# One VectorE instruction in place of three for the equality matrix of an edge group, in a two-layer graph network kernel

## The chip, the cores and the metric

The kernel runs on one core of a Trainium2 chip. The metric is the time on the device in microseconds (us); lower is better. The kernel before took 1492.21 us (median of 3 runs, 1490.57 to 1494.2).

The engines are TensorE (PE, with its weight loads as PEld), VectorE (DVE), ScalarE (ACT), GpSimd (POOL) and SyncE (SP), which issues plain DMAs. Indirect DMAs (gathers and scatters by a column of row numbers) are issued by GpSimd here. Everything is in float32.

## The reference, cut to what matters

There are 50000 nodes with 128 features and 12500 edges, sorted by `dst`. Two graph layers follow one another, each with a residual and a layer norm:

```python
edge_index = jnp.stack([src, dst])
x = _layernorm(x + _L0_gnn_ref(x, edge_index, W1, b1, W2, b2, Wout, bout))
x = _layernorm(x + _L1_gnn_ref(x, edge_index, edge_attr_128, V1, c1, V2, c2, eps))

def _L0_gnn_ref(x, edge_index, ...):          # self loops are added to the edges
    x1 = relu(mean_of_neighbours(x)  @ W1 + b1)   # segment_sum(x[col], row) / degree
    x2 = relu(mean_of_neighbours(x1) @ W2 + b2)
    return concatenate([x1, x2], -1) @ Wout + bout

def _L1_gnn_ref(x, edge_index, edge_attr, ...):
    msg = relu(x[src] + edge_attr)
    agg = segment_sum(msg, dst)
    h = (1 + eps) * x + agg
    return relu(h @ V1 + c1) @ V2 + c2
```

What matters for the change: rows of edges that share a target node have to be summed before they are added to a table in memory. For that the kernel makes a 0/1 matrix that says which edges of a group have the same target.

## The kernel before

The edges are cut into 33 groups (`G`) of 384: `W` = 3 columns of `P` = 128. The nodes are cut into 98 dense groups of 512. Three edge phases run one after another, each over the 33 edge groups, and a last phase runs over the dense groups:

- **Phase 0** (about 176 to 475 us in the profile): sums of `x` by `src`, added to the table `C` (`sums_a_a` in the profile). 46 dense groups of the first layer run beside it.
- **Phase 1** (475 to 830 us): the same for the first hidden layer `x1` of the edges' nodes. It first gathers the sums of phase 0. The other dense groups run beside it.
- **Phase 2** (830 to 1150 us): the nodes at the edges are finished (second hidden layer, norm), written to the table `Y`, and messages are summed by `dst` and added to the table `A2`. No dense group runs here.
- **Last phase** (to 1490 us): the second layer on all nodes. Its start waits for the last edge results.

For each edge group and phase VectorE makes the matrix `S` (`equal`, L927 to L935): `S[p, c, q]` is 1 where row number q of the group (`rb`, the same 384 numbers on each partition) equals row number p of column c (`raw`). `S` has a ring of R = 5 buffers, as have `rb`, `V` and `U`. `count_earlier` (L937) reads `S` on VectorE in phases 0 and 2 to find the first edge of each node. TensorE multiplies `S` with the rows (`sum_equal`, L1227), ScalarE copies the sums to `U`, or to `x_src` in phase 2 (`copy_sums`), and GpSimd then adds the rows to the table in memory, three indirect DMAs for a group (`add_rows`, L559 to L567, and `add_messages`).

GpSimd's queue is written out by hand. In phase 0 it is for each group three adds to `C` (L566) and two or three gathers of `x` (L534). In phase 1 it is three adds (L566) and three gathers of sums (`gather_a0`, L542). In phase 2 it is three gathers (`gather_sums`, L550), three writes to `Y` (`put_y`, L625), and at some groups three adds to `A2` (L575). The adds of a group wait until those of the group before have landed in memory (`added`), and for ScalarE's copy (`aU`).

VectorE's queue is also written by hand, step by step. In phases 0 and 1 `equal` for the next group stands between two operations of a dense group: after `add_c2` (L903) and `add_bout` (L895), both with two inputs in SBUF, and ahead of `residual` (L857), with one input in PSUM. In phase 2 it stands between `message` (L1086) and `residual_e` (L1102). `equal` waits for the load of `rb` and for TensorE's sums of an earlier group. Its last instruction raises `dS`, for which TensorE, SyncE (the next `rb`) and `count_earlier` wait.

Of the kernel before, what the change touches and what calls it, by code (L numbers as in the profile page):

```python
# [23 lines left out]
ALU = mybir.AluOpType  # L24
# [5 lines left out]
W = 3  # L30
# [58 lines left out]
def wait(eng, sem, value):  # L89

    if not (isinstance(value, int) and value == 0):
        eng.wait_ge(sem, value)


def gnn(nc, x, src, dst, edge_attr, w1, b1, w2, b2, wout, bout, v1, c1, v2, c2, eps, out):
    N, D = x.shape
    E = src.shape[0]
    P = 128
# [53 lines left out]
    with ctx:  # L152
        def sb(name, shape, dt=F32):
            return ctx.enter_context(nc.sbuf_tensor(name, shape, dt))

        def ring(name, shape, dt=F32, slots=R):
            return [sb(f"{name}{i}", shape, dt) for i in range(slots)]
# [24 lines left out]
        raw = [sb(f"raw{n}", [P, T]) for n in range(2)]  # L182
# [19 lines left out]
        S = ring("S", [P, W, W * P])  # L202
        rb = ring("rb", [P, W * P])
# [619 lines left out]
        def _(dve):  # L823
            v = nc.vector
# [102 lines left out]
            def equal(ph, d, presums):  # L927

                which = 1 if ph == 2 else 0
                wait(dve, rb_in[d.slot], 16 * (ph * len(range(d.slot, G, R)) + d.lap + 1))  # L930
                wait(dve, pU, presums)
                for c in range(W):
                    ins = v.tensor_scalar(S[d.slot][:, c, :], rb[d.slot][:, :], raw[which][:, bass.ds(W * d.k + c, 1)], None,  # L933
                                          ALU.is_equal)
                ins.then_inc(dS, 1)  # L935

            def count_earlier(ph, d):  # L937
                if ph == 2 and d.is_any(0):
# [82 lines left out]
            for ph in range(2):  # L1021
                presums = G * ph
                equal(ph, edge(0), presums)
                if ph == 0:
                    for f in (count_earlier, mask_rows, add_spare, write_rows):
# [7 lines left out]
                def step(s, ph=ph):  # L1033
                    g, h = halves(ph, s)
                    if ph == 1:
                        lagging(add_b1, s, 1, G)
                        lagging(lambda d: add_a0(1, d), s, -1, G)
                    if g:
                        dense_1(g)
                    if ph == 1:  # L1040
                        lagging(lambda d: invert_degree(1, d), s, -1, G)

                    lagging(lambda d: equal(ph, d, seq(ph, d) - 1 - ph), s, -1, G)
                    if g:
                        dense_2(g)
                    if ph == 0:
                        lagging(lambda d: count_earlier(0, d), s, -1, G)
                    else:
                        lagging(lambda d: mean(1, d), s, -1, G)
                    if g:  # L1050
                        dense_3(g)
                    if ph == 0:
                        lagging(lambda d: mask_rows(0, d), s, -1, G)
                    if g:
                        dense_4(g)
                    if ph == 0:
                        lagging(lambda d: add_spare(0, d), s, -1, G)
                        lagging(lambda d: write_rows(0, d), s, -1, G)
                    if h:
                        dense_step(h)  # L1060

                for k in range(G + ph * LAG1):
                    step(edge(k))

            equal(2, edge(0), 2 * G)
            for f in (count_earlier, mask_rows, add_spare, write_rows):
                f(2, edge(0))
# [343 lines left out]
```

## Time and profile before

| | |
|---|---|
| median of 3 runs | 1492.21 us |
| the profiled execution | 1491.61 us |
| its span | 1489.9 us |
| PE busy | 1099.7 us (74%) |
| DVE busy | 1025.4 us (69%) |
| ACT busy | 791.1 us (53%) |
| POOL busy | 1047.4 us (70%) |
| `S` (L933), 297 instructions | 111.6 us |

The span is the time from the first to the last instruction of the program; the 1.7 us between it and the execution's own time lie around it. Busy time is the union of an engine's instructions. An instruction of VectorE may start before the one in front has ended in the record, so the recorded durations of neighbours overlap by some 0.08 us; the distance from start to start is what an instruction takes from its queue. An "issue" gap is time in which the engine waited for nothing that the profile shows.

### The profile page before, as it was taken

Reading aid. Unit: us, or ns where it says so; the run is one execution under the profiler, and the core shown is the slowest. Engines: PE = TensorE matmul, PEld = TensorE weight load, DVE = VectorE, ACT = ScalarE, POOL = GpSimd, SP = SyncE. Lnnn points to the kernel's source line nnn. Section 1 sums busy time; section 2 is a strip of 40 time slices with the busy share of each in tenths; the row PEclk is TensorE's granted clock in tenths of the full one; section 3 lists DMA queues with packets and bytes.
Section 4 is the critical chain, followed back from the end, with each engine's and each line's share of the span. In section 5 each row is a group of like instructions: output and inputs, shape, how many; then the busy total and the mean of one; then the engine's idle time right before and its main releaser. Section 6 shows DMA issues by size and latency. Waiting matters only on the chain.

```text
span 1489.9 us, 24957 instructions
## 1 busy us (share of the span) xinstructions
PE 1099.7 (74%) x6919; PEld 868.3 (58%) x6919; DVE 1025.4 (69%) x4295; ACT 791.1 (53%) x1812; POOL 1047.4 (70%) x849
## 2 busy tenths in 40 slices
PE   0500399999985798898985378767767398899997
PEld 0300377777763677676775266556565275577775
DVE  1310299999964576667765489778777277899997
ACT  0300267676754466566663144444344167789986
POOL 6777577888877787777776777888877755445423
PEclk9955699999998899999998598888888689999999
DMA  7999877777667678887778333434432478999996
GB/s 271 414 417 417 299 155 156 157 152 149 145 136 181 160 194 204 220 217 205 197 183 193 74 106 108 107 93 108 109 94 66 106 207 243 265 297 310 307 300 204
DMA packets 216253, 295.09 MB, mean 198 GB/s; under 512 B 24678, under 2 KB 140948, under 8 KB 212532
## 3 DMA queue, kind: packets, MB, share of 16 engines
q1 hardware_dynamic: 155924, 234.03, 46.7%
q0 software_dynamic: 60192, 59.46, 24.0%
q8 instruction: 58, 0.95, 0.3%
q14 instruction: 79, 0.65, 0.1%
HBM read 136.46 MB, written 156.94 MB: 197 GB/s over the span
## 4 chain that ended last, share of the span: by engine, by line
POOL 42%; issue 19%; DMA 17%; DVE 10%; SPq 7%; PE 3%; ACT 1%; POOLq 0%; DVEq 0%
POOL sums_a_a L566 18%; DMA sums_a_a<-U,to_a 9%; POOL x_dst L550 6%; SPq L352 6%; POOL table_y L625 5%; POOL sums_a L575 5%; POOL x_src L534 4%; POOL a_dst L542 4%; DMA xt<-in_x 3%; DVE st L866 3%; DVE yd L857 2%; DMA x_dst<-sums_a 2%; DMA dst_as_float<-V 1%; DVE mv L875 1%; DMA x_dst<-sums_a_a,src_i 1%
## 5 line engine op out<-in xcount | busy, mean ns | idle before, releaser
L566 POOL DMA_INDIRECT sums_a_a<-U,to_a x198 | 330.7, 1670 | 106.0 <-issue 50.6
L670 ACT ACTIVATE yd<-yd,nm,rs 128x128 f32<-128x128 f32 x662 | 273.4, 481 | 0.9 <-DVE nm L888 0.9
L575 POOL DMA_INDIRECT sums_a<-x_src,dst_i x99 | 159.3, 1609 | 124.2 <-DMA sums_a<-x_src,dst_i 101.4
L866 DVE BATCH_NORM_STATS2 st<-yd 128x6 f32<-128x128 f32 (+1 forms) x782 | 167.9, 276 | 0.1
L1211 PE MATMUL bY<-wos,x1T 128*128 128x128 f32 (+1 forms) x782 | 154.5, 280 | 12.8 <-DVE yd L857 11.5
L1233 PEld LDWEIGHTS bU<-V,S 128*128 128x128 f32 x1188 | 147.1, 200 | 25.5 <-ACT V L721 18.4
L1233 PE MATMUL bU<-V,S 128*128 128x128 f32 x1188 | 151.4, 284 | 9.6 <-ACT V L721 9.0
L1211 PEld LDWEIGHTS bY<-wos,x1T 128*128 128x128 f32 (+1 forms) x782 | 125.8, 195 | 48.4 <-issue 47.0
L1211 PE MATMUL bY<-wos,x2T 128*128 128x128 f32 (+1 forms) x782 | 153.9, 279 | 0.0
L550 POOL DMA_INDIRECT x_dst<-sums_a_a,src_i x99 | 126.2, 1275 | 31.8 <-issue 28.0
L1190 PEld LDWEIGHTS bT<-ident,xt 128*128 128x128 f32 x391 | 49.8, 143 | 149.9 <-DMA xt<-in_x 97.9
L895 DVE TENSOR_TENSOR xt<-xt,bor 128x512 f32<-128x512 f32 x98 | 66.9, 683 | 99.8 <-PE bT L1190 99.8
L857 DVE TENSOR_TENSOR yd<-bY,xt 128x512 f32<-128x512 f32 x147 | 100.2, 682 | 49.4 <-PE bY L1211 39.5
L1190 PE MATMUL bT<-ident,xt 128*128 128x128 f32 x391 | 60.2, 277 | 97.1 <-DMA xt<-in_x 97.1
L1197 PE MATMUL bH<-xT,w1s 128*128 128x512 f32 x196 | 104.6, 615 | 34.9 <-ACT xT L656 34.9
L534 POOL DMA_INDIRECT x_src<-in_x,src_i x99 | 104.5, 1055 | 30.2 <-issue 30.2
L625 POOL DMA_INDIRECT table_y<-x_dst,to_y x99 | 101.4, 1024 | 33.2 <-issue 29.9
L542 POOL DMA_INDIRECT a_dst<-sums_a_a,unit_i x99 | 102.3, 1033 | 30.2 <-issue 29.3
L933 DVE TENSOR_SCALAR S<-rb,raw 128x384 f32<-128x384 f32 x297 | 111.6, 430 | 15.6 <-PE bU L1233 7.9
L1211 PEld LDWEIGHTS bY<-wos,x2T 128*128 128x128 f32 (+1 forms) x782 | 121.3, 196 | 0.0
L527 POOL DMA_INDIRECT x_dst<-in_x,dst_i x99 | 95.4, 964 | 36.7 <-issue 29.9
L1364 PE MATMUL bH<-xT,v1s 128*128 128x512 f32 x196 | 110.5, 646 | 3.5 <-ACT xT L801 1.7
(124 smaller groups left out, 2595.4 us busy)
## 6 DMA issues: line engine op xcount, KB each, us to landing
sums_a_a<-x_src SPq DMA_DIRECT2D x28, 1848.0 KB, 50.4
xt<-in_x SPq DMA_DIRECT2D x97, 256.0 KB, 5.0
table_y<-yd SPq DMA_DIRECT2D x97, 256.0 KB, 2.8
xt<-table_y SPq DMA_DIRECT2D x97, 256.0 KB, 3.9
x_dst<-sums_a SPq DMA_DIRECT2D x97, 256.0 KB, 4.0
out<-yd SPq DMA_DIRECT2D x97, 256.0 KB, 3.6
sums_a<-zeros SPq DMA_DIRECT2D x29, 768.0 KB, 6.0
rb<-src_as_float SPq DMA_DIRECT2D x66, 192.0 KB, 4.5
```

The source lines that it names most:

```text
L534: pool.indirect_dma_start(out=x_src[:, W * d.k + c, :], out_offset=None, in_=x, in_offset=rows_of(src_i, W * d.k + c)).then_inc(xs_got[d.s ...
L542: pool.indirect_dma_start(out=a0_dst[d.slot][:, c, :], out_offset=None, in_=C_units, in_offset=rows_of(unit_i, W * d.k + c)).then_inc(gath ...
L550: pool.indirect_dma_start(out=sums_src[d.slot][:, c, :], out_offset=None, in_=C, in_offset=rows_of(src_i, W * d.k + c)).then_inc(gathered[ ...
L566: pool.indirect_dma_start(out=C_units, out_offset=rows_of(index, W * s.k + c), in_=UU[s.slot][:, c, :], in_offset=None, compute_op=ALU.add ...
L575: pool.indirect_dma_start(out=A2, out_offset=rows_of(to_a2, W * s.k + c), in_=x_src[:, W * s.k + c, :], in_offset=None, compute_op=ALU.add ...
L625: pool.indirect_dma_start(out=Y, out_offset=rows_of(to_y, W * b.k + c), in_=yc[b.slot][:, c, :], in_offset=None).then_inc(y_put[b.slot], 16)
L670: ins = nc.scalar.activation(y[0:p, q, :], y[0:p, q, :], ACT.Identity, scale=rs[g.slot][0:p, q:q + 1], bias=nm[g.slot][0:p, q:q + 1])
L857: v.tensor_tensor(yd[g.slot][0:p, 0:j, :], bank_y[0:p, 0:j * D].rearrange("p (j d) -> p j d", j=j), xt[g.slot][0:p, 0:j, :], ALU.add).then ...
L866: ins = v.bn_stats(st[0:p, q, :], y[0:p, q, :])
L933: ins = v.tensor_scalar(S[d.slot][:, c, :], rb[d.slot][:, :], raw[which][:, bass.ds(W * d.k + c, 1)], None, ALU.is_equal)
L1211: ins = mm(bY[0:p, q * D:(q + 1) * D], t[:, q * p:(q + 1) * p], wo_sb[:, h, :], start=(h == 0), stop=(h == 1))
L1233: ins = mm(bU[:, a * width:(a + 1) * width], S[s.slot][:, b, a * P:(a + 1) * P], rows, start=(b == 0), stop=(b == W - 1))
```

## The change

`equal` writes the whole of `S` for a group, 3 x 384 elements on each partition, by one `tensor_tensor` in place of three `tensor_scalar`. The row numbers `rb` are repeated over the three columns (a step of 0 on the outer dimension) and the three columns of `raw` are repeated over the 384 positions (a step of 0 on the inner one). The waits ahead and the signal behind are the same. There are 99 such groups of instructions, one for each edge group and phase.

```diff
                 wait(dve, rb_in[d.slot], 16 * (ph * len(range(d.slot, G, R)) + d.lap + 1))
                 wait(dve, pU, presums)
-                for c in range(W):
-                    ins = v.tensor_scalar(S[d.slot][:, c, :], rb[d.slot][:, :], raw[which][:, bass.ds(W * d.k + c, 1)], None,
-                                          ALU.is_equal)
-                ins.then_inc(dS, 1)
+                v.tensor_tensor(S[d.slot][:, :, :], rb[d.slot][:, :].unsqueeze(1).broadcast_to([P, W, W * P]),
+                                raw[which][:, W * d.k:W * (d.k + 1)].unsqueeze(2).broadcast_to([P, W, W * P]),
+                                ALU.is_equal).then_inc(dS, 1)
```

No other instruction changes its place. Lines behind the change move up by one (L943 before is L942 after). VectorE's queue in phase 0, from the dense group's `add_c2` to the first reading of `S` by `count_earlier` (an ISA row), before:

```order
L903 TENSOR_TENSOR yd<-yd,c2r 128x512 [waits aN]
L895 TENSOR_TENSOR xt<-xt,bor 128x512 [waits pT]
L933 TENSOR_SCALAR S<-rb,raw 128x384 [waits pU,rb_in0]
L933 TENSOR_SCALAR S<-rb,raw 128x384 x2
L857 TENSOR_TENSOR yd<-bY,xt 128x512 [waits y_out2,dX,pY]
```

and the same place after:

```order
L903 TENSOR_TENSOR yd<-yd,c2r 128x512 [waits aN]
L895 TENSOR_TENSOR xt<-xt,bor 128x512 [waits pT]
L932 TENSOR_TENSOR S<-rb,raw 128x1152 [waits pU,rb_in0]
L857 TENSOR_TENSOR yd<-bY,xt 128x512 [waits y_out2,dX,pY]
L942 ISA V,count<-S,earlier 128x384 [waits dSi,dS]
```

The three rows of L933 have become one row of L932 that covers 1152 elements on each partition; its neighbours are the same.

## Rows read from the trace of the kernel before

**Rows 1.** The page: busy time by engine; the chain that ended last.

```profile
PE 1099.7 (74%) x6919; PEld 868.3 (58%) x6919; DVE 1025.4 (69%) x4295; ACT 791.1 (53%) x1812; POOL 1047.4 (70%) x849
...
POOL 42%; issue 19%; DMA 17%; DVE 10%; SPq 7%; PE 3%; ACT 1%; POOLq 0%; DVEq 0%
```

**Rows 2.** Stretches of the three edge phases: us, busy time (instructions) of each engine.

```profile
170.00:475.00 305.00, 277.48 (x1822) 220.85 (x1822) 253.33 (x1099) 200.13 (x442) 234.63 (x162) 0.98 0.71 153
475.00:830.00 355.00, 285.51 (x1906) 231.10 (x1906) 225.09 (x834) 195.40 (x447) 271.63 (x204) 0.93 0.76 192
830.00:1150.00 320.00, 225.78 (x1331) 187.59 (x1332) 250.46 (x976) 132.43 (x314) 251.49 (x210) 0.83 0.38 99
```

**Rows 3.** Waits of the adds in phases 0 and 1: us, times, longest.

```profile
POOL sums_a_a L566 <- DMA sums_a_a<-U,to_a: 15.7, 13, 4.5
...
POOL sums_a_a L566 <- DMA sums_a_a<-U,to_a: 30.8, 18, 4.3
```

**Rows 4.** Lines: ns minimum/median/maximum, first and last start; two of phase 0.

```profile
L731 ACT ACTIVATE U<-bU x33: 501/501/502, 176.4 to 427.8; 128x396 f32<-128x396 f32 x33
...
L566 POOL DMA_INDIRECT sums_a_a<-U,to_a x99: 1554/1623/2125, 177.8 to 471.2; - x99
...
L542 POOL DMA_INDIRECT a_dst<-sums_a_a,unit_i x99: 943/1018/1416, 475.7 to 798.5; - x99
```

**Rows 5.** VectorE by line and shape: busy us, mean ns, idle time before.

```profile
L933 DVE TENSOR_SCALAR S<-rb,raw 128x384 f32<-128x384 f32 x297 | 111.6, 430 | 15.6 <-PE bU L1233 7.9 <-DMA rb<-src_as_float 7.7
...
L895 DVE TENSOR_TENSOR xt<-xt,bor 128x512 f32<-128x512 f32 x97 | 66.4, 684 | 99.8 <-PE bT L1190 99.8
...
L1091 DVE TENSOR_TENSOR x_dst<-x_dst,c2r 128x384 f32<-128x384 f32 x33 | 18.2, 550 | 0.0
...
L988 DVE TENSOR_TENSOR a_dst<-a_dst,inv 128x384 f32<-128x384 f32 x33 | 18.0, 545 | 0.0
```

**Rows 6.** VectorE in phase 0, in order of time: start us, us.

```profile
303.19 0.68 DVE L895 TENSOR_TENSOR xt<-xt,bor 128x512 f32<-128x512 f32 x1
303.79 1.22 DVE L933 TENSOR_SCALAR S<-rb,raw 128x384 f32<-128x384 f32 x3
304.94 0.67 DVE L857 TENSOR_TENSOR yd<-bY,xt 128x512 f32<-128x512 f32 x1
```

**Rows 7.** Three places where a GpSimd instruction starts inside one of VectorE.

```profile
321.97 0.68 DVE L857 TENSOR_TENSOR yd<-bY,xt 128x512 f32<-128x512 f32 x1
...
322.11 1.58 POOL L566 DMA_INDIRECT sums_a_a<-U,to_a  x1 [0.31 <-issue]
...
285.79 0.68 DVE L903 TENSOR_TENSOR yd<-yd,c2r 128x512 f32<-128x512 f32 x1
...
285.86 2.12 POOL L566 DMA_INDIRECT sums_a_a<-U,to_a  x1 [0.30 <-issue]
...
691.43 1.04 DVE L933 TENSOR_SCALAR S<-rb,raw 128x384 f32<-128x384 f32 x3
...
691.90 1.14 POOL L542 DMA_INDIRECT a_dst<-sums_a_a,unit_i  x1 [0.30 <-issue]
```

**Rows 8.** One group of phase 2: VectorE around `S`, GpSimd's first two gathers.

```profile
1003.11 0.55 DVE L1096 TENSOR_TENSOR a_dst<-x_src,bor 128x384 f32<-128x384 f32 x1
1003.59 0.55 DVE L1091 TENSOR_TENSOR x_dst<-x_dst,c2r 128x384 f32<-128x384 f32 x1
1004.05 0.55 DVE L1086 TENSOR_TENSOR pre<-x_dst 128x384 f32<-128x384 f32 x1
1004.52 1.11 DVE L933 TENSOR_SCALAR S<-rb,raw 128x384 f32<-128x384 f32 x3
...
1010.11 0.56 DVE L978 TENSOR_TENSOR x_dst<-x_src,x_dst 128x384 f32<-128x384 f32 x1 [1.92 <-DMA x_dst<-sums_a_a,src_i]
...
1003.04 2.42 POOL L550 DMA_INDIRECT x_dst<-sums_a_a,src_i  x1 [0.30 <-issue]
1005.77 0.96 POOL L550 DMA_INDIRECT x_dst<-sums_a_a,src_i  x1 [0.30 <-issue]
```

## The prediction, made before the changed kernel was run

> **What bounds the kernel now.** I read the page first. No engine is busy for more than 74% of the span, and the chain that ended last is 42% POOL and 19% issue, against 10% DVE [rows 1]. So GpSimd's queue is the first suspect, not VectorE. The stretches by phase show it: in phase 0 POOL is busy 234.6 of 305 us with 162 instructions, and each has a gap of 0.30 us ahead of it [rows 2, 7]. 162 x 0.3 is 49 us, so POOL's queue is taken for 283 us. In phase 1 it is 271.6 + 204 x 0.3 = 333 of 355 us, in phase 2 251.5 + 210 x 0.3 = 314.5 of 320 us. What is left in phases 0 and 1 is mostly the wait for the adds of the group before to land, 15.7 and 30.8 us [rows 3].
>
> The other engines follow POOL. In phase 0 the last copy of sums by ScalarE starts at 427.8 us, the last add on POOL at 471.2 us [rows 4]: the sums lie ready 43 us before POOL gets to them. In phase 2 VectorE waits 1.92 us in the group shown for a gather that POOL issued [rows 8]. So the time is what POOL's queue takes from 176 to 1150 us, and VectorE's own time counts little there. VectorE bounds only the last phase, which has no `S`.
>
> **The change on VectorE itself.** Removed: three instructions with a mean of 430 ns each [rows 5]. From the start of the triple to the next instruction it is 304.94 - 303.79 = 1.15 us [rows 6]. Added: one two-input instruction of 1152 elements. The same kind takes 684 ns for 512 elements and 550 ns for 384 [rows 5], so 134 / 128 = 1.05 ns an element, and 550 + 768 x 1.05 = 1.35 us in the record. From start to start, the one of 512 takes 303.79 - 303.19 = 0.60 us [rows 6], so the new one takes 0.60 + 640 x 1.05 ns = 1.27 us. An input with a step of 0 on the inner dimension costs nothing more: L988 has one, and takes 545 ns for 384 [rows 5]. So VectorE gets 1.27 - 1.15 = 0.12 us longer in each of 99 groups, 12 us in all. I put this at nothing on the path. It is covered by VectorE's idle time: 305 - 253.3 = 52 us in phase 0, 130 us in phase 1, 70 us in phase 2 [rows 2]. `S` comes some 0.2 us later to TensorE, which is covered by the 43 us of lead in phase 0 and is about 0.2 us against a wait of 1.9 us in phase 2. If that cover were gone, the price would be the 12 us.
>
> **The change on GpSimd.** This is the term that decides. Rows 7 show what an instruction on VectorE does to an indirect DMA that starts inside it. Beside L857, whose one input is in PSUM, the add that starts at 322.11 takes 1.58 us, near the minimum of 1.554 [rows 4]. The add that starts at 285.86, 0.07 us into L903 with both inputs in SBUF, takes 2.12 us, 0.54 more than at 322.11, and L903 had 0.61 us to go. The gather that starts 0.47 us into the triple of `S` takes 1.14 us against a minimum of 0.943 [rows 4, 7], 0.20 more; the three stand 0.35 us apart and last some 0.41, so the second, then running, had about 0.25 us to go. So an indirect DMA waits until the one VectorE instruction that it met has ended, less some 0.07 us, and slips in ahead of the next one. Three short instructions let it in at two places inside `S`. One long one doesn't.
>
> The Trainium skill says of this (SBUF — State Buffer, section "SBUF: two separate sides") that VectorE and GpSimd share a port pair as an exclusive lock for a whole instruction, taken by a VectorE op in a 2-port mode, or by one with two SBUF inputs against a GpSimd op that reads SBUF. By that rule the trace agrees on L903. By the box "The DVE blocks DMA trap" of the same section, which tells of descriptors that can't be written while a 2-port op runs, the change would be a gain, since a two-input op is no 2-port op; that is one of the rivals below.
>
> The sum, phase by phase, with starts of POOL taken as random against `S`:
>
> Phase 0: POOL starts an instruction every 305 / 162 = 1.88 us. An instruction of 1.27 us catches those of its first 1.2 us, 1.2 / 1.88 = 0.64 starts a group or 21 in 33 groups, for half its length less 0.07, so 0.55 us: 11.6 us. The triple catches 1.05 / 1.88 = 0.56 starts a group, 18 in all, for 0.17 - 0.07 = 0.10 us: 1.8 us. The difference is +10 us, and all of it is on the path but for what falls in front of a wait for landing, say +9.
>
> Phase 1: a start every 355 / 204 = 1.74 us, so 22.8 x 0.55 = 12.5 us less 2 us: +10.5. Here half of POOL's instructions are gathers that stand in front of a wait for the adds to land, which took up 30.8 us, 18 times in 33 groups [rows 3]; there a longer gather only shortens the wait. I take two thirds: +7.
>
> Phase 2: the starts are not random. POOL's gathers follow VectorE in step. In the group shown the first starts 1.5 us before `S`, the second at 1005.77, which is 1.25 us behind the start of `S` [rows 8], just where the new instruction ends. So few starts fall into it: +2 us.
>
> Together 9 + 7 + 2 = +18 us on 1491.6 us of the profiled execution, 0.6 us under the median: 1510 us. Bounds: the starts may fall as luckily as in phase 2 everywhere, +6 us; or all of phase 1 may count and the 12 us of VectorE too, +33 us.
>
> **Rivals.**
>
> *A lock that is handed on, slower still (1541 us).* In rows 8 the gather of 1003.04 takes 2.42 us, 1.46 more than its neighbour of 0.96. It met L1096 and was not let in ahead of L1091 or L1086: it ends 0.86 us after L1086's end at 1004.60, which is about a gather's own length. So a chain of two-input instructions of 384 elements kept it out from first to last, and `S`, a `tensor_scalar`, let it in. The new `S` is a two-input instruction right behind that chain. If it takes the place in the chain, the gather is kept out for 1.27 us more in most groups of phase 2, some 25 of 33: +32 us on top of +18, less the 1 or 2 us counted twice, so 1541. Against it speaks phase 0, where the add met L903 and came in ahead of L895, also two-input, right behind it [rows 6, 7]: the wait of 0.54 us would have been 1.1. It can only be seen after.
>
> *Lower waits on GpSimd, faster (1487 us).* If the new instruction with its steps of 0 doesn't hold what the gather needs, what `S` costs POOL today goes away: 1.8 us in phase 0, two thirds of 2 us in phase 1, and a little in phase 2, so some -5 us. For it speaks the skill's box; against it L988, with the same kind of input, and L903.
>
> *Hidden, no change (1493 us).* If longer instructions on POOL move its later starts out of `S`, as the two engines fall in step, the waits for landing in phase 1 and the slack of phase 2 take in the rest. Phase 2 shows that such a step can be found. Less than 3 us would be left.
>
> *VectorE becomes the bound.* In phase 0 VectorE is busy for 83% and PE for 91% [rows 2]; if they rather than POOL set the pace, the price is 33 x 0.12 = 4 us in phase 0 and at most 12 us in all, 1504 us at most. The 43 us of lead speak against it; it lies in the range.
>
> **How the numbers follow.** The main case, 1498 to 1525 us, has 0.52. The chain rival has 0.26, VectorE as the bound 0.04; these are slower too, 0.82. Hidden has 0.10, and faster 0.08. What a measurement can tell from no change is about 0.2%, 3 us. The predicted time is that of the main case, 1510. The range goes from 1494, which leaves out faster and most of hidden, to 1545, above the chain rival.
>
> **What would show it.** In the profile after: `S` as 99 instructions of about 1.35 us, and DVE busy up by about 12 us. L566 with a median above its 1623 ns now [rows 4], its maximum near 1.6 + 1.2 = 2.8 us, and gathers of up to 2.2 us where they start inside `S`. In phase 2, the first L550 of a group at 2.4 us (main case) or at 3.6 us (chain rival). The last phase as long as before, starting later. The prediction is wrong if L566 and L542 that start inside `S` have their minimum durations, if the phases 0 and 1 don't grow though POOL's busy time does, or if `S` takes other than 1.35 us.

## The result, and the profile after

| | median us | lowest to highest | runs |
|---|---|---|---|
| before | 1491.39 | 1489.88 to 1494.2 | 4 |
| with one `tensor_tensor` | 1533.09 | 1527.35 to 1539.88 | 4 |

The ratio is 1.0279 [1.0233, 1.0326]: the change costs 41.7 us. The forecast was 18. The time lies inside the range and the sign was right, but more than half of the cost had no place in the sum. The profiled execution after took 1539.88 us, 6.8 above the median, so it shows a little more loss than the medians do; that of before was at its median.

The page of the changed kernel: span, busy time by engine, the chain that ended last.

```profile
span 1538.1 us, 24759 instructions
PE 1106.4 (72%) x6919; PEld 875.1 (57%) x6919; DVE 1045.5 (68%) x4097; ACT 790.8 (51%) x1812; POOL 1102.9 (72%) x849
POOL 37%; issue 21%; DMA 20%; PE 8%; DVE 8%; SPq 6%; ACT 1%; POOLq 0%; DVEq 0%; ACTq 0%
```

Against [rows 1] POOL has the same 849 instructions and is busy 55.5 us longer. No instruction of POOL was touched. DVE is busy 20.1 us longer with 198 instructions fewer.

To see where the time went I cut both traces at three marks that follow the work and not the clock: the first L542 (end of phase 0), the last L566 (end of phase 1) and the last L625 (end of phase 2). Of before they are at 475.7 us [rows 4], 830.0 and 1179.9. After, the lines in question are (ns minimum/median/maximum, first and last start):

```profile
L542 POOL DMA_INDIRECT a_dst<-sums_a_a,unit_i x99: 940/987/2232, 486.4 to 815.5; - x99
L566 POOL DMA_INDIRECT sums_a_a<-U,to_a x198: 1552/1622/2919, 177.8 to 847.3; - x198
L625 POOL DMA_INDIRECT table_y<-x_dst,to_y x99: 954/974/3637, 884.5 to 1227.2; - x99
L550 POOL DMA_INDIRECT x_dst<-sums_a_a,src_i x99: 942/1087/3702, 850.9 to 1186.6; - x99
```

Busy time of each engine between these marks, first before, then after (columns as in [rows 2]):

```profile
170.00:475.70 305.70, 277.48 (x1822) 220.85 (x1822) 253.33 (x1099) 200.13 (x442) 235.04 (x162) 0.97 0.71 153
475.70:830.00 354.30, 285.51 (x1906) 231.10 (x1906) 225.09 (x834) 195.40 (x447) 271.22 (x203) 0.93 0.76 192
830.00:1179.90 349.90, 239.44 (x1419) 198.98 (x1419) 260.69 (x1011) 139.04 (x330) 275.69 (x228) 0.83 0.37 94
1179.90:1489.90 310.00, 273.31 (x1663) 202.47 (x1663) 260.16 (x1250) 240.67 (x565) 143.63 (x120) 0.95 0.90 266
```

```profile
170.00:486.40 316.40, 278.60 (x1822) 221.84 (x1822) 259.66 (x1035) 198.98 (x442) 248.67 (x163) 0.96 0.68 147
486.40:847.30 360.90, 285.50 (x1906) 230.48 (x1906) 232.99 (x768) 195.05 (x447) 281.99 (x203) 0.93 0.76 189
847.30:1227.20 379.90, 242.96 (x1419) 202.97 (x1419) 267.17 (x947) 139.85 (x330) 305.76 (x229) 0.82 0.34 87
1227.20:1538.10 310.90, 273.58 (x1663) 203.59 (x1663) 259.18 (x1250) 241.10 (x565) 143.20 (x120) 0.95 0.90 265
```

| | stage, us | POOL busy, us | forecast |
|---|---|---|---|
| phase 0 | +10.7 | +13.6 | +9 |
| phase 1 | +6.6 | +10.8 | +7 |
| phase 2 | +30.0 | +30.1 | +2 |
| last phase | +0.9 | -0.4 | 0 |

In phase 2 the stage grows by what POOL is busy longer, to 0.1 us, with the clock of TensorE as before (0.82 against 0.83). In phases 0 and 1 a part of POOL's longer time is taken back: between the marks its waits for the adds to land shrink from 17.8 and 26.1 us to 12.7 and 20.8. ([rows 3] are cut at 450 us and not at the end of phase 0, so their 30.8 us hold some of phase 0.) Phase 0 and phase 1 of before, then of after:

```profile
POOL sums_a_a L566 <- DMA sums_a_a<-U,to_a: 17.8, 14, 4.5
...
POOL sums_a_a L566 <- DMA sums_a_a<-U,to_a: 26.1, 16, 4.3
...
POOL sums_a_a L566 <- DMA sums_a_a<-U,to_a: 12.7, 9, 4.3
...
POOL sums_a_a L566 <- DMA sums_a_a<-U,to_a: 20.8, 14, 4.3
```

What happens in phase 2 is in the order of time. After, the same place as [rows 8], in another group:

```profile
1038.16 0.55 DVE L1090 TENSOR_TENSOR x_dst<-x_dst,c2r 128x384 f32<-128x384 f32 x1
1038.43 2.84 POOL L550 DMA_INDIRECT x_dst<-sums_a_a,src_i  x1 [0.30 <-issue]
1038.63 0.55 DVE L1085 TENSOR_TENSOR pre<-x_dst 128x384 f32<-128x384 f32 x1
1039.10 1.35 DVE L932 TENSOR_TENSOR S<-rb,raw 128x1152 f32<-128x1152 f32 x1
...
1041.58 1.09 POOL L550 DMA_INDIRECT x_dst<-sums_a_a,src_i  x1 [0.30 <-issue]
```

The gather starts inside L1090. Two-input instructions of 384 elements and then `S` follow back to back, and it ends at 1041.27, 0.82 us after `S` does at 1040.45. Before, the gather in [rows 8] ended 0.86 us after L1086, and the triple of `S` behind it held up nothing. The new `S` has joined the chain and keeps the gather out to its own end. The maximum of L550 went from 2644 to 3702 ns, the mean of its 99 instructions from 1275 to 1499 ns, 22 us in all. That is the rival "a lock that is handed on", which was given 0.26. Of the other indirect DMAs of the phase, the adds to `A2` (L575) took 6.2 us more in all and the gathers L534 2.2.

### The profile page after: what moved, and what is told of

It reads as the page before. It is cut to its first block, busy times and chain, and to the rows that moved or that the text cites. A ratio compares the mean times of both kernels' runs of the same rounds, so it can differ in the third digit from the quotient of the medians.

```text
span 1538.1 us, 24759 instructions
## 1 busy us (share of the span) xinstructions
PE 1106.4 (72%) x6919; PEld 875.1 (57%) x6919; DVE 1045.5 (68%) x4097; ACT 790.8 (51%) x1812; POOL 1102.9 (72%) x849
## 4 chain that ended last, share of the span: by engine, by line
POOL 37%; issue 21%; DMA 20%; PE 8%; DVE 8%; SPq 6%; ACT 1%; POOLq 0%; DVEq 0%; ACTq 0%
POOL sums_a_a L566 14%; POOL sums_a L575 8%; DMA sums_a_a<-U,to_a 6%; SPq L352 6%; POOL x_dst L550 5%; DMA sums_a<-x_src,dst_i 4%; POOL x_src L534 4%; POOL a_dst L542 3%; DMA x_dst<-sums_a_a,src_i 3%; DMA xt<-in_x 3%; POOL table_y L625 3%; PE bU L1232 2%; PE bY L1210 2%; DVE st L866 2%; DVE yd L857 1%
## 5 line engine op out<-in xcount | busy, mean ns | idle before, releaser
L566 POOL DMA_INDIRECT sums_a_a<-U,to_a x198 | 341.2, 1723 | 97.5 <-issue 52.4
L575 POOL DMA_INDIRECT sums_a<-x_src,dst_i x99 | 164.9, 1666 | 122.9 <-DMA sums_a<-x_src,dst_i 100.0
L550 POOL DMA_INDIRECT x_dst<-sums_a_a,src_i x99 | 148.4, 1499 | 31.9 <-issue 24.7
L932 DVE TENSOR_TENSOR S<-rb,raw 128x1152 f32<-128x1152 f32 x99 | 132.9, 1342 | 21.7 <-DMA rb<-src_as_float 12.3
L534 POOL DMA_INDIRECT x_src<-in_x,src_i x99 | 112.6, 1137 | 30.2 <-issue 29.9
L895 DVE TENSOR_TENSOR xt<-xt,bor 128x512 f32<-128x512 f32 x98 | 66.8, 682 | 96.0 <-PE bT L1189 96.0
L542 POOL DMA_INDIRECT a_dst<-sums_a_a,unit_i x99 | 110.3, 1114 | 30.2 <-issue 28.3
L625 POOL DMA_INDIRECT table_y<-x_dst,to_y x99 | 100.8, 1018 | 33.1 <-issue 29.9
L1254 PE MATMUL bE<-ident,x_dst 128*128 128x128 f32 x99 | 22.2, 344 | 131.6 <-DVE x_dst L987 131.6
```

The source lines that it names most:

```text
L534: pool.indirect_dma_start(out=x_src[:, W * d.k + c, :], out_offset=None, in_=x, in_offset=rows_of(src_i, W * d.k + c)).then_inc(xs_got[d.s ...
L542: pool.indirect_dma_start(out=a0_dst[d.slot][:, c, :], out_offset=None, in_=C_units, in_offset=rows_of(unit_i, W * d.k + c)).then_inc(gath ...
L550: pool.indirect_dma_start(out=sums_src[d.slot][:, c, :], out_offset=None, in_=C, in_offset=rows_of(src_i, W * d.k + c)).then_inc(gathered[ ...
L566: pool.indirect_dma_start(out=C_units, out_offset=rows_of(index, W * s.k + c), in_=UU[s.slot][:, c, :], in_offset=None, compute_op=ALU.add ...
L575: pool.indirect_dma_start(out=A2, out_offset=rows_of(to_a2, W * s.k + c), in_=x_src[:, W * s.k + c, :], in_offset=None, compute_op=ALU.add ...
L625: pool.indirect_dma_start(out=Y, out_offset=rows_of(to_y, W * b.k + c), in_=yc[b.slot][:, c, :], in_offset=None).then_inc(y_put[b.slot], 16)
```

## Experiments

All ratios are to the kernel before on the same chip. Its medians there were 1492.13 us (first four kernels), 1491.87 (next four) and 1490.11 (last three). "Phase 2" is the stretch from the last L566 to the last L625, as above: 349.9 us before, 379.9 after. The order of VectorE in a group of phase 2 is before and after: `add_a1` (L1122), `normalise_e` (L1078), `add_bout_e` (L1096), `add_c2e` (L1091), `message` (L1086), `equal` (`S`), `residual_e` (L1102, reads PSUM), `count_earlier`.

### Where the cost is: one half of the change at a time

**new_in_phase_2** makes only the `S` of phase 2 by the new instruction.

```diff
+                if ph == 2:
+                    v.tensor_tensor(S[d.slot][:, :, :], rb[d.slot][:, :].unsqueeze(1).broadcast_to([P, W, W * P]),
...
+                else:
+                    for c in range(W):
+                        ins = v.tensor_scalar(S[d.slot][:, c, :], rb[d.slot][:, :], raw[which][:, bass.ds(W * d.k + c, 1)], None,
```

> The one tensor_tensor makes S in phase 2 only; phases 0 and 1 keep the three tensor_scalars. Theory (the lock is handed on along the chain of two-input instructions of phase 2, through the new S): the first gather (L550) of most groups takes about 3.6 us in place of 2.4, and the kernel is slower by 25 x 1.27 = 30 us, ratio 1.020. Rival (the cost is a random catch of GpSimd starts, alike in all phases): a third of the whole, 14 us, ratio 1.009. Rival (VectorE's own time): 33 x 0.12 = 4 us, ratio 1.003.

Measured: 1521.64 us (4 runs), ratio 1.0199 [1.0176, 1.0221], so +29.5 us, with gathers of up to 3.7 us:

```profile
L550 POOL DMA_INDIRECT x_dst<-sums_a_a,src_i x99: 943/1077/3695, 835.7 to 1165.9; - x99
```

**new_in_phases_0_1** is the same with `if ph != 2`.

> The one tensor_tensor makes S in phases 0 and 1 only. Theory: what is left of the loss, 42 - 30 = 12 us, from indirect DMAs that start inside S and wait for its end (up to 2.9 us for an add, 2.2 us for a gather); in the traces phase 0 was 7 us and phase 1 10 us longer. Ratio 1.008 to 1.012. Rival (random catch alike in all phases): 28 us, 1.019. Rival (VectorE's time): 8 us, 1.005.

Measured: 1502.78 us (4 runs), 1.0065 [1.0041, 1.0089], +10.6 us. L550 is as before:

```profile
L550 POOL DMA_INDIRECT x_dst<-sums_a_a,src_i x99: 942/992/2644, 854.1 to 1157.2; - x99
```

The two halves add up: 29.5 + 10.6 = 40 of 41.7. The failed term is phase 2, and it is worth some seven tenths of the change.

### Is it the length of the instruction, or its kind?

**three_tensor_tensors** keeps three instructions of 384 elements, but of the two-input kind.

```diff
-                v.tensor_tensor(S[d.slot][:, :, :], rb[d.slot][:, :].unsqueeze(1).broadcast_to([P, W, W * P]),
-                                raw[which][:, W * d.k:W * (d.k + 1)].unsqueeze(2).broadcast_to([P, W, W * P]),
-                                ALU.is_equal).then_inc(dS, 1)
+                for c in range(W):
+                    ins = v.tensor_tensor(S[d.slot][:, c, :], rb[d.slot][:, :],
+                                          raw[which][:, W * d.k + c:W * d.k + c + 1].broadcast_to([P, W * P]),
+                                          ALU.is_equal)
+                ins.then_inc(dS, 1)
```

> S by three tensor_tensors of 384 elements in all phases. They take VectorE longer than the one (3 x 0.47 = 1.41 us against 1.27), but each is short. Theory for phases 0 and 1: a GpSimd start inside S waits for the end of one short instruction, so adds stay under 2.2 us and these phases lose at most 5 us in place of 17. For phase 2 the theory has the lock handed on from one two-input instruction to the next: the first gather at about 3.7 us and +33 us. Together about 1491 + 38 = 1529 us. Rival (only the length of one instruction holds GpSimd out, nothing is handed on into S): about 1495 us. Rival (VectorE's time): slower than the one tensor_tensor, 1540 us.

Measured: 1537.77 us (4 runs), 1.0305 [1.0277, 1.0334], as slow as the change itself. Up to the end of phase 1 it is as late as the long instruction (last L566 at 846.6 us against 847.3). In order of time, phase 0:

```profile
298.00 1.49 DVE L933 TENSOR_TENSOR S<-rb,raw 128x384 f32<-128x384 f32 x3
298.16 2.83 POOL L566 DMA_INDIRECT sums_a_a<-U,to_a  x1 [0.95 <-DMA sums_a_a<-U,to_a]
```

The add starts 0.16 us into the first of the three and ends at 300.99, 1.50 after the end of the third, which is nearly its whole undisturbed 1.55. It was let in at neither of the two joints. Others were. In the phases 0 and 1 of this trace 29 indirect DMAs start inside a part of `S` that has another part behind it. Compared by their time over the minimum with what that part still had to run (the counts below are made the same way), 15 were let in at the part's end and 14 waited for one or two parts more. At the joints of the `tensor_scalar` triple of before, none that had to wait was passed over (22 cases). In my sum an indirect DMA always slips in ahead of VectorE's next instruction; between two-input instructions that is true about half the time here. The kernel is as slow as with one instruction of 1152 elements, so it is the kind that costs, not the length.

### Is it the place behind the chain?

**new_behind_psum** has the new `S`, in phase 2 moved behind `residual_e`, which has one input in PSUM.

```diff
                 lagging(message, s, 3, G)
-                lagging(lambda d: equal(2, d, 2 * G + max(d.k - L, 0)), s, -1, G)
                 lagging(residual_e, s, 2, G)
+                lagging(lambda d: equal(2, d, 2 * G + max(d.k - L, 0)), s, -1, G)
```

> The one tensor_tensor in all phases, but in phase 2 equal stands behind residual_e, whose one input is in PSUM, in place of ahead of it, so that it no longer follows the chain of three two-input instructions. Theory: the chain ends at L1085, the first gather is back at 2.4 us, and phase 2 gets back 25 to 30 us: about 1506 us. Starts of the second gather may now fall into S, which costs up to 33 x 0.6 = 20 us of that again: up to 1525 us. Rival (the length of S alone counts, wherever it stands): 1533 us as after the change.

Measured: 1516.03 us (4 runs), 1.0173 [1.0146, 1.0201].

```profile
L550 POOL DMA_INDIRECT x_dst<-sums_a_a,src_i x99: 942/1021/2124, 849.1 to 1157.3; - x99
```

No gather is above 2.1 us, where the change had 3.7, though every instruction is the same and only two have changed places. Phase 2 takes 352.9 us in the profiled execution, 3.0 over before. By the medians the move takes back 17 us of the change (1533.1 to 1516.0), and the rest, 23.9 over before, is more than the 10.6 of phases 0 and 1. The profiled execution (1511.17) lay 5 us under its own median, so the trace makes the move look somewhat better than it is. That the place behind the chain is the cause of the 3.7 us stands on the gathers' own durations; how much of the 30 us it is stands between 17 and 27.

**old_chain_broken** asks the same of the old `S`: it puts `S` and `residual_e` between the three two-input instructions.

```diff
                 lagging(add_bout_e, s, 2, G)
-                lagging(add_c2e, s, 3, G)
-                lagging(message, s, 3, G)
                 lagging(lambda d: equal(2, d, 2 * G + max(d.k - L, 0)), s, -1, G)
+                lagging(add_c2e, s, 3, G)
                 lagging(residual_e, s, 2, G)
+                lagging(message, s, 3, G)
```

> The kernel before (three tensor_scalars), with the order of phase 2 changed to add_bout_e, equal, add_c2e, residual_e, message, so that no two two-input instructions on SBUF stand next to each other: between them are the tensor_scalars and the one with an input in PSUM. Theory (the wait of 1.46 us of the first gather is a lock handed on along the chain): the first gather waits for one instruction at most, 0.5 us, in place of 1.46, so 25 x 1.0 = 25 us less: about 1467 us, ratio 0.983. Rival (the gather waits for something else, or VectorE or the PE sums set phase 2): 1491 us. Later messages for TensorE could give some of it back, up to 10 us.

Measured: 1501.96 us (9 runs), 1.0071 [1.0047, 1.0096]: slower, where a gain was expected. Half of the expectation is there: no gather takes over 1.7 us, and POOL is busy for 252.7 us in phase 2, 23 less than before.

```profile
L550 POOL DMA_INDIRECT x_dst<-sums_a_a,src_i x99: 942/982/1694, 834.1 to 1145.1; - x99
```

But the phase takes 355.7 us. What ends last has changed: `message` now comes too late for ScalarE, ScalarE for TensorE, and POOL itself waits for VectorE. Waits in 850 to 1190 us (us in total, times, longest), three rows of before and then the same three of this run:

```profile
ACT V L721 <- DVE pre L1086: 25.9, 33, 2.5
...
PE bU L1233 <- ACT V L721: 8.0, 7, 3.5
...
POOL table_y L625 <- DVE x_dst L1091: 3.4, 1, 3.4
...
ACT V L721 <- DVE pre L1086: 82.3, 33, 3.0
...
PE bU L1233 <- ACT V L721: 58.6, 33, 3.5
...
POOL table_y L625 <- DVE x_dst L1091: 35.8, 18, 3.4
```

The gathers' gain was real and was spent on a new wait. An order has to break the chain and still bring `message` early.

### What VectorE's own time is worth

**old_plus_bn_stats** has the old `S` with one more instruction ahead of each triple. It reads one constant and writes a tile that nobody reads.

```diff
                 wait(dve, pU, presums)
+                v.bn_stats(spent[:, :], ident[:, :])
                 for c in range(W):
```

> The kernel before with one more bn_stats of 128 elements ahead of the three tensor_scalars of each group: 0.19 us more on VectorE from start to start (the new tensor_tensor costs it 0.12 us more), by an instruction with one input, beside which GpSimd's instructions kept their minimum. Theory (VectorE's time is covered): no change, within 3 us. Rival (VectorE's time is what the change costs): 99 x 0.19 = 19 us slower, ratio 1.013.

Measured: 1495.86 us (10 runs), 1.0019 [0.9994, 1.0044]. From its start to that of the triple it takes 0.20 us, so some 20 us more on VectorE in 99 groups, and between nothing and 6.6 us arrive at the end. The change adds 12 us by the starts, so its own share is small, but it isn't shown to be nothing.

### What ends the chain?

Two kernels put one more two-input instruction between `message` and the new `S`. Its result is not used. **in_place_behind_chain** writes in place, as L903 and L895 of phase 0 do, where an add was let in [rows 7], and has 3 x 128 elements. **four_columns_behind_chain** has the size of L903 and L895, 4 x 128, but writes another tile than it reads.

```diff
+            def filler(b):
+                v.tensor_tensor(ye[b.k % 2][:, :, :], ye[b.k % 2][:, :, :],
+                                c2_row[:, :].unsqueeze(1).broadcast_to([P, W, D]), ALU.add)
...
                 lagging(message, s, 3, G)
+                lagging(filler, s, 3, G)
                 lagging(lambda d: equal(2, d, 2 * G + max(d.k - L, 0)), s, -1, G)
```

```diff
+            def spent():
+                return x1T[1][:, :].rearrange("p (a b) -> p a b", b=D)
...
+            def filler(b):
+                v.tensor_tensor(spent()[:, :, :], earlier[:, 0:2, :].rearrange("p c d -> p (c d)")[:, 0:512].rearrange("p (a b) -> p a b", b=D),
+                                c2_row[:, :].unsqueeze(1).broadcast_to([P, 4, D]), ALU.add)
```

> The changed kernel with one more tensor_tensor of 3 x 128 elements that writes the tile it reads (ye, no longer needed), between message (L1085) and the new S in phase 2. It tells what ends a chain. In phase 0 add_bout (L895), which writes in place and has 4 x 128 elements, was not handed the lock by add_c2 (L903). If writing in place is what ends it: the first gather is let in at L1085's end, 2.4 us, and phase 2 is 30 us shorter than after the change. If not: the chain is 0.47 us longer, the first gather takes 4.1 us, and phase 2 is some 12 us longer.

> The changed kernel with one more tensor_tensor of 4 x 128 elements at the same place, from tiles to another tile (not in place). If the four columns (512 elements) are what ends a chain: the first gather takes 2.4 us and phase 2 is 30 us shorter than after the change. If not: the first gather takes 4.3 us and phase 2 is some 15 us longer.

Measured: 1543.93 us (2 runs), 1.0344 [1.0292, 1.0396], and 1551.19 (2 runs), 1.0392 [1.0341, 1.0444]. Neither ends the chain. The longest gathers grow by the filler, to 4167 and 4299 ns. The second kernel in order of time:

```profile
1104.39 3.44 POOL L550 DMA_INDIRECT x_dst<-sums_a_a,src_i  x1 [0.31 <-issue]
1104.58 0.55 DVE L1085 TENSOR_TENSOR pre<-x_dst 128x384 f32<-128x384 f32 x1
1105.05 0.68 DVE L1128 TENSOR_TENSOR x1T<-earlier,c2r 128x512 f32<-128x512 f32 x1
...
1105.65 1.35 DVE L932 TENSOR_TENSOR S<-rb,raw 128x1152 f32<-128x1152 f32 x1
```

The gather ends at 1107.83, again 0.83 after the end of `S` at 1107.00. So neither writing in place alone nor the size alone is what let the add in behind L903; the two together were not tried. One more such instruction on VectorE, 33 times, makes the kernel 11 and 18 us slower than the change alone.

### Orders that break the chain and keep `message` early

**old_spread** has the old `S`. `normalise_e` (three small `tensor_scalar`) stands between `add_bout_e` and `message`, and `add_c2e` comes behind `S`.

```diff
                 lagging(add_a1, s, 1, G)
-                lagging(normalise_e, s, 3, G)
                 lagging(add_bout_e, s, 2, G)
-                lagging(add_c2e, s, 3, G)
+                lagging(normalise_e, s, 3, G)
                 lagging(message, s, 3, G)
                 lagging(lambda d: equal(2, d, 2 * G + max(d.k - L, 0)), s, -1, G)
+                lagging(add_c2e, s, 3, G)
                 lagging(residual_e, s, 2, G)
```

> The kernel before (three tensor_scalars), with the order of phase 2 changed to add_a1 (PSUM), add_bout_e, normalise_e (tensor_scalars), message, equal (tensor_scalars), add_c2e, residual_e (PSUM): no two two-input instructions on SBUF side by side, and message some 0.5 us earlier than before, not 1.9 us later as in the order that broke the chain first. Theory: the first gather waits for one instruction at most, and nothing of it is given back through a late message: 20 to 30 us less, 1465 us, ratio 0.98. Rival (behind GpSimd's queue the loop of VectorE, ScalarE and TensorE takes as long anyway): phase 2 as before, 1491 us.

Measured: 1480.4 us (6 runs), 0.9932 [0.9905, 0.9958]. It is the fastest of all kernels here, 9.7 us under the one before. Phase 2 takes 339.0 us with POOL busy for 252.4, 23 less than before.

```profile
L550 POOL DMA_INDIRECT x_dst<-sums_a_a,src_i x99: 946/992/1374, 833.0 to 1127.8; - x99
```

Of the 23 us that POOL is rid of, 11 come off the phase. As in old_chain_broken, but less, other waits come up (POOL's wait for L1091 grows from 3.4 to 17.9 us), and 1465 was too hopeful.

**old_message_first** is a milder order of the same kind.

```diff
                 lagging(normalise_e, s, 3, G)
-                lagging(add_bout_e, s, 2, G)
-                lagging(add_c2e, s, 3, G)
                 lagging(message, s, 3, G)
                 lagging(lambda d: equal(2, d, 2 * G + max(d.k - L, 0)), s, -1, G)
+                lagging(add_bout_e, s, 2, G)
                 lagging(residual_e, s, 2, G)
+                lagging(add_c2e, s, 3, G)
```

> The kernel before (three tensor_scalars) with the order normalise_e, message, equal, add_bout_e, residual_e (PSUM), add_c2e in phase 2: message 0.9 us earlier than before, the chain broken, and add_bout_e and residual_e as late as before. Theory: as old_spread, about 1465 us; the write to Y may wait for add_c2e, which is 1.5 us later than before, for up to 5 us in all. Rival: 1491 us.

Measured: 1485.51 us (12 runs), 0.9973 [0.9955, 0.9992]: a smaller gain, gathers of up to 1.54 us.

**new_spread** has the new `S` in the order of old_spread.

> The one tensor_tensor for S, in the same order as old_spread. Here message, the new S and add_c2e are again three two-input instructions side by side, 0.47 + 1.27 + 0.47 us. Theory (handed on): a GpSimd instruction that meets message waits up to 2.2 us; phase 2 is some 25 us longer than with old_spread. Rival (what counted was the length of the chain ahead of S, L1095 and L1090): phase 2 as long as with old_spread plus 4 us.

Measured: 1500.02 us (9 runs), 1.0061 [1.0042, 1.0081], 19.6 over old_spread and 33 us under the change in its own order. Phase 2 takes 342.2 us, only 3 more than with the old `S`, where the expectation's theory said 25 and its rival 4. Of the 19.6 us the phases 0 and 1 have 13.4. Here `message` and the new `S` still stand back to back, and gathers do start inside `message`, but they are let in between the two:

```profile
890.90 0.56 DVE L1085 TENSOR_TENSOR pre<-x_dst 128x384 f32<-128x384 f32 x1
891.38 1.35 DVE L932 TENSOR_TENSOR S<-rb,raw 128x1152 f32<-128x1152 f32 x1
...
891.13 1.16 POOL L550 DMA_INDIRECT x_dst<-sums_a_a,src_i  x1 [0.31 <-issue]
```

The gather ends at 892.29, while `S` runs until 892.73. None of the 14 indirect DMAs that start inside `message` waits for `S`. In the order of before (the trace of the change) all 29 that were waiting at this same joint were passed over, also the four adds that had met `message` first. So the two instructions themselves don't decide it, but something around them does. Where an instruction of POOL meets `S` itself, it waits for its end and no longer:

```profile
1000.40 1.35 DVE L932 TENSOR_TENSOR S<-rb,raw 128x1152 f32<-128x1152 f32 x1
...
1000.70 2.49 POOL L575 DMA_INDIRECT sums_a<-x_src,dst_i  x1 [0.30 <-issue]
1001.67 0.55 DVE L1090 TENSOR_TENSOR x_dst<-x_dst,c2r 128x384 f32<-128x384 f32 x1
```

It ends at 1003.19, 1.44 after the end of `S` at 1001.75, which is about what an add takes undisturbed (1.55 [rows 4]), though L1090 was next with two inputs. That holds for all 25 that start inside `S` there.

## Why the prediction was off, step by step

**The bound.** Right for the phases that decide. POOL's queue set the phases 0, 1 and 2: in phase 2 it was busy 30.1 us longer and the phase took 30.0 longer. But "the time is what POOL's queue takes" has an end, and not far off: with POOL 23 us less busy, old_spread gained 11 and old_chain_broken lost 6. That VectorE bounds the last phase isn't shown: TensorE is busy for 273.3 of its 310.0 us, VectorE for 260.2. The sum made no use of it.

**The change on VectorE itself.** 99 instructions, 1342 ns each in the mean, as forecast (1.35). Start to start it is as forecast too:

```profile
304.08 1.35 DVE L932 TENSOR_TENSOR S<-rb,raw 128x1152 f32<-128x1152 f32 x1
305.35 0.68 DVE L857 TENSOR_TENSOR yd<-bY,xt 128x512 f32<-128x512 f32 x1
```

1.27 us. DVE's busy time rose by 20.1 us and not by the 12 that I gave as a sign. The recorded time of `S` went from 111.6 [rows 5] to 132.9 us, and it is records that busy time adds up, not starts; the sign was badly chosen, the term wasn't. That this time is covered: borne out for most of it, by old_plus_bn_stats.

**The change on GpSimd: what an indirect DMA waits for.** Right for one instruction, wrong for several. It does wait for the end of the two-input instruction that it meets: up to 2919 ns for L566 after, at a forecast of 2.8. But "slips in ahead of the next one" was read from `tensor_scalar` triples and from one pair, L903 and L895, and made a rule. In phase 2 new_in_phase_2 and the two fillers refute it, and inside an `S` of three parts it holds about half the time.

The Trainium skill (SBUF — State Buffer, section "SBUF: two separate sides") describes the lock as one that whoever starts first has for its whole instruction. For one instruction that GpSimd meets the traces agree (L903, and `S` in new_spread). In the chain of phase 2 the wait went on past that instruction: the gather above waited for what was left of L1090, and then for L1085 and `S`, 2.84 us in all against some 1.0 undisturbed. Its box "The DVE blocks DMA trap" was behind the rival of a gain. What I had worked out from it, that a two-input instruction would leave the descriptors alone, isn't what the trace shows: the add that met L903 took 2.12 us in place of 1.58 [rows 7].

**Phases 0 and 1, +9 and +7.** The right order of size. The trace shows +10.7 and +6.6, but of an execution 6.8 us over the median. Alone, in four runs, the two cost 10.6 us with an interval of 6 to 13, under my 16. What I missed by can't be told finer than that: new_in_phases_0_1 shows +20 to the end of phase 1 in a profiled execution 6 us above its median. The waits for landing took in a part of POOL's longer time: of its 24.4 us more in the two phases of the trace 17.3 arrived, where I had allowed for a third of phase 1 and 1 us of phase 0. L566's median hardly rose (1622 against 1619 ns over all 198), its mean did, from 1670 to 1723. A median says nothing of a minority that is caught, so it was a poor sign.

**Phase 2, +2. This step failed.** I read only the second gather of [rows 8], which starts just where the new `S` ends, and wrote that few starts fall into it. The first gather starts earlier and was in the chain already, at 2.42 us. What counts is not what starts inside `S` but what waits when `S` starts. The rival had it: +32 for 25 groups at 1.27 us, and the runs show +29.5. The row against it, L903 with L895, wasn't a chance: in the trace of before all 32 indirect DMAs that had to wait for L903 were let in ahead of L895. But it says how that pair behaves, and the chain of [rows 8] is the place that the change touches: at L1096 to L1091 GpSimd was passed over in 7 of 7 cases, at L1091 to L1086 in 10 of 13 (those that met the first of the two first). That row should have weighed more.

**The rivals.** Handed on: true in phase 2, and about half the time within `S` when it is made of three; its 1541 was 8 us too much, of which some 5 lie in the phases 0 and 1 (16 forecast, 10.6 measured). Lower waits on GpSimd: refuted in each phase. Hidden: true for some 7 us of POOL's time. VectorE as the bound: up to 6.6 us for 20 us on VectorE (old_plus_bn_stats), so at most some 4 us for the 12 of the change.

**Open.** What decides whether VectorE's next instruction goes ahead of the waiting GpSimd. It does in the chain of phase 2, from `message` to `S` when they stand behind that chain, and into and out of both fillers. It doesn't at L903 to L895, from `message` to `S` in new_spread, from `S` to L1090 there, and between `tensor_scalar`. Both happen between the parts of three_tensor_tensors (15 let in, 14 not), and from L895 to the new `S` in the phases 0 and 1 of the changed kernel (8 let in, 2 not). For the fillers size alone and writing in place alone are ruled out. A semaphore wait of the second instruction isn't enough to let GpSimd in, since L1091 has some in the kernel's code and goes ahead. How far into the first instruction the DMA starts doesn't decide it alone either: 0.07 to 0.54 us into L903 of before all are let in, 0.13 to 0.28 us into L1090 of the changed kernel all are passed over.

## What to carry to other kernels

Where GpSimd issues indirect DMAs and sets the pace, an instruction on VectorE with both inputs in SBUF can cost twice: its own time, and in a chain the time of those that stand back to back with it, charged to the gather or add that happens to wait. Keep such instructions apart by `tensor_scalar` ones or by ones that read PSUM, and don't merge three `tensor_scalar` into one two-input instruction to save on their number. Check by the maxima of the indirect DMAs, and watch that the instruction that others wait for isn't moved back.

## What the hardware showed that I had not expected

- A GpSimd indirect DMA can wait through five VectorE instructions in a row, from `add_bout_e` to `S` with the filler between: 4.30 us (four_columns_behind_chain) against 0.94 with nothing in the way.
- `S` of three two-input parts can be as closed to GpSimd as one of 1152 elements: the maxima of L566 are 2917 and 2919 ns. But in 15 of 29 cases GpSimd was let in between two parts.
- The same two instructions, `message` and the new `S`, kept GpSimd out in all 29 cases in the order of the kernel before, and let it in between them in all 14 cases of new_spread.
- Two instructions of VectorE put in another place, with nothing taken out (old_spread), take 23 us off GpSimd's busy time and 9.7 us off the kernel.
